# The auxiliary pass of a score tile moved ahead of the excess product

### What is the reference?

```python
def _L0_attn_ref(x, W_Q, b_Q, W_K, b_K, W_V, b_V, W_O, b_O):
    Q = jnp.einsum('btd,hkd->bthk', x, W_Q) + b_Q
    K = jnp.einsum('btd,hkd->bthk', x, W_K) + b_K
    V = jnp.einsum('btd,hkd->bthk', x, W_V) + b_V
    scores = jnp.einsum('bqhk,bshk->bhqs', Q, K) / jnp.sqrt(jnp.asarray(d_head, x.dtype))
    attn = jax.nn.softmax(scores, axis=-1)
    out_h = jnp.einsum('bhqs,bshk->bqhk', attn, V)
    return jnp.einsum('bqhk,hdk->bqd', out_h, W_O) + b_O
...
x = x + _L0_attn_ref(_layernorm(x, axis=-1), ...)
x = x + _L0_ffn_ref(_layernorm(x, axis=-1), L0_ffn_wg, L0_ffn_W, L0_ffn_b)
x = x + _L1_attn_ref(_layernorm(x, axis=-1), ...)      # causal
x = x + _L1_ffn_ref(...)
x = x + _L2_attn_ref(...)
x = x + _L2_ffn_ref(...)
x = x + _L3_attn_ref(...)                              # region mask and key bias
x = x + _L3_ffn_ref(...)
```

### Which lines change?

The first score tile of each row block is split in two functions. The auxiliary pass of both heads is issued first and opens the accumulation; the excess product of the first unit, with its waits, comes behind it; then the three products of Q and K follow, head by head in turn, and close the accumulation. The waits of the score tile (the row of maxima, the free banks) now stand ahead of the excess product.

```diff
+                def shifts(p, k):
+
+                    c, tiles = L.steps[k]
+                    j, q0, _ = tiles[0]
+                    for h2 in range(2):
+                        mm(ps[:, SCA + h2, q0:CH], auxK[head(h2), j * P:(j + 1) * P],
+                           auxQ[p][head(h2), c * CH + q0:(c + 1) * CH], True, False)
+
+                def scores_on_shifts(p, k):
+
+                    c, tiles = L.steps[k]
+                    j, q0, _ = tiles[0]
+                    for m, (kk, qq) in enumerate(((Kh[p], Qh[p]), (Kh[p], Ql[p]), (Kl[p], Qh[p]))):
+                        for h2 in range(2):
+                            ins = mm(ps[:, SCA + h2, q0:CH], kk[head(h2), j * P:(j + 1) * P],
+                                     qq[head(h2), c * CH + q0:(c + 1) * CH], False, m == 2)
+                            if m == 2:
+                                ins.then_inc(s["st_ready"], 1)
+
...
                     c = L.steps[2 * g][0]
-                    if 0 in units:
-                        m, u = units[0]
-                        at_least(pe, s["top_ready"], L.NTOP * m + L.tops_to[u])
-                        excess(m, m % 2, u, MAXB)
                     if g == 0:
                         pe.wait_ge(s["lo_ready"], 8 * n + 8)
...
                     for sl, m, u in L.units_in(x - 1):
                         if sl:
                             pe.wait_ge(s["relu_ready"], L.NR * m + L.relus_to[u] + 1)
-                    scores(n, p, 2 * g, 0)
+                    shifts(p, 2 * g)
+                    if 0 in units:
+                        m, u = units[0]
+                        at_least(pe, s["top_ready"], L.NTOP * m + L.tops_to[u])
+                        excess(m, m % 2, u, MAXB)
+                    scores_on_shifts(p, 2 * g)
                     at_least(pe, s["p_ready"], 2 * (tiles))
```

### What does the profiler show before the change?

The page is one execution under the profiler, slowest core; times in us unless marked ns, Lnnn a source line. Parts: engine busy times, 40 slices in busy tenths (PEclk is TensorE's granted clock), DMA queues, the critical chain, the costliest instruction groups (busy, mean ns, idle before and its releaser), DMA issues.

```text
span 3767.7 us, 66449 instructions
## 1 busy us (share of the span) xinstructions
PE 3593.2 (95%) x24697; PEld 2099.3 (56%) x24697; DVE 2840.2 (75%) x5643; ACT 2347.5 (62%) x4045; POOL 472.3 (13%) x518
## 2 busy tenths in 40 slices
PE   5999999999999977999999997899999999999999
PEld 3555555555555544565566554355555555555655
DVE  6777878878787766777777777577777877878785
ACT  4666666666666635666666653566666666666664
POOL 2000000000000012323322321000000000001000
PEclk9999999999999988999999997899999999999999
DMA  1000000000000000000000000000000000000000
GB/s 49 8 9 11 10 9 10 9 8 13 7 8 10 13 8 3 16 16 13 16 11 16 14 13 6 20 8 9 8 13 7 10 12 8 9 8 11 7 10 15
DMA packets 43641, 43.14 MB, mean 11 GB/s; under 512 B 16210, under 2 KB 30298, under 8 KB 43066
## 3 DMA queue, kind: packets, MB, share of 16 engines
q1 hardware_dynamic: 43322, 38.88, 3.5%
HBM read 36.38 MB, written 1.69 MB: 10 GB/s over the span
## 4 chain that ended last, share of the span: by engine, by line
PE 87%; DVE 6%; ACT 2%; issue 2%; SPq 1%; POOL 1%; DMA 1%; DVEq 0%; POOLq 0%
PE ps L601 83%; DVE over L1416 1%; PE ps L888 1%; PE ps L949 1%; DVE wexp L1416 1%; PE ps L960 1%; SPq L516 1%; DMA auxQ<-mrow 1%; DVE V L1324 0%; DVE stats L1312 0%; DVE acc L1393 0%; PE ps L986 0%; ACT over L1121 0%; ACT wexp L1121 0%; SPq L472 0%
## 5 line engine op out<-in xcount | busy, mean ns | idle before, releaser
L1393 DVE TENSOR_TENSOR acc<-acc,work 128x1024 f32<-128x1024 f32 (+2 forms) x1152 | 1384.0, 1201 | 62.8 <-ACT work L1106 18.5
L601 PE MATMUL ps<-work,V 128*64 128x512 f32 (+3 forms) x5376 | 1232.9, 579 | 0.0
L601 PE MATMUL ps<-Qh,Kh 64*128 64x512 f32 (+3 forms) x2688 | 864.6, 482 | 22.8 <-DMA auxQ<-mrow 9.6
L1103 ACT ACTIVATE work<-ps 128x512 f32<-128x512 f32 (+1 forms) x1344 | 791.5, 589 | 90.0 <-PE ps L601 85.7
L1416 DVE CUSTOM_DVE_ANT_0 over<-ps,over,mpart 128x512 f32<-128x512 f32 (+3 forms) x642 | 423.3, 697 | 501.5 <-PE ps L601 493.4
L1106 ACT ACTIVATE work<-ps 128x512 f32<-128x512 f32 (+1 forms) x1344 | 797.8, 594 | 0.0
L601 PEld LDWEIGHTS ps<-work,V 128*64 128x64 f32 x5376 | 448.4, 137 | 542.0 <-issue 444.5
L601 PE MATMUL ps<-Qh,Kl 64*128 64x512 f32 (+3 forms) x2688 | 734.0, 387 | 0.0
L601 PE MATMUL ps<-Ql,Kh 64*128 64x512 f32 (+3 forms) x2688 | 728.8, 383 | 0.0
L601 PE MATMUL ps<-auxQ,auxK 64*128 64x512 bf16 (+3 forms) x2688 | 722.3, 380 | 0.0
L1088 ACT ACTIVATE over<-ps 128x1024 f32<-128x1024 f32 (+1 forms) x321 | 315.9, 984 | 575.5 <-PE ps L601 575.5
(11 more groups left out here) (197 smaller groups left out, 2921.9 us busy)
## 6 DMA issues: line engine op xcount, KB each, us to landing
rden<-inverse_sums SPq DMA_DIRECT2D x186, 128.0 KB, 2.9
auxQ<-mrow SPq DMA_DIRECT2D x384, 1.0 KB
wqk<-in_wqk SPq DMA_DIRECT2D x24, 128.0 KB, 2.5
dcomp<-rden SPq DMA_DIRECT2D x186, 2.0 KB
wv<-in_wv SPq DMA_DIRECT2D x24, 64.0 KB, 2.3
inverse_sums<-rcomp SPq DMA_DIRECT2D x93, 4.0 KB, 1.3
work<-in_mlp_w SPq DMA_DIRECT2D x1, 1024.0 KB
work<-in_c_aux SPq DMA_DIRECT2D x1, 1024.0 KB, 4.9
```

Source lines behind the costliest of these rows:

```text
L601: return pe.matmul(o, w, m, start=start, stop=stop, skip_group_check=True)
L1103: act.activation(work[:, 2 * e, q0:CH], ps[:, b, q0:CH], ACT.Exp, scale=L.scale)\
L1393: dve.tensor_tensor(o, o, work[:, slots[two]:slots[two] + 2, q0:CH], ALU.add).then_inc(s["acc_ready"], 1)
```

### How fast was the old version?

| what | value |
|---|---|
| profiled execution | span 3767.7 us |
| PE (TensorE) busy | 3593.2 us, 95% |
| DVE (VectorE) busy | 2840.2 us, 75% |
| ACT (ScalarE) busy | 2347.5 us, 62% |
| chain that ended last | PE 87%, DVE 6%, ACT 2% |
| matmuls auxQ,auxK (auxiliary pass) | 2688, 722.3 us busy, 380 ns each |
| matmuls Kd,Qh (excess product) | 1504, 351.4 us busy |
| ACT L1088 (clip of the first unit) | 321, mean 984 ns |
| PE L601 waits for DVE mcol L1416 | 9.6 us in 11 waits |
| PE L601 waits for DMA auxQ<-mrow | 9.6 us in 14 waits, longest 1.1 us |

### Faster or slower?

The kernel now needs 0.79% more time.

The changed kernel took 3799.23 us (median of 4 runs, 3798.11 to 3800.66) against 3769.6 us for the kernel before (median of 4 runs): ratio 1.0079, 95% interval 1.0064 to 1.0093. That is 29.6 us slower. The granted clock is 0.98 of full speed in both profiled executions.

The account below looks back on a forecast made before the run. The prediction took TensorE to set the end, handing work to and from ScalarE with almost no slack. Terms of +47, -10 and +4 us summed to +41 us, giving 3810 us, range 3776 to 3838 us.

Parts of the forecast that it names:

- a later excess product delays the clip: In each block, ScalarE's clip and first four exponentials start about 0.24 us later; the fourth tile has no room for it.
- the clip starts 0.24 us later: At the block's head, one auxiliary matmul pair ahead of the excess product puts the clip back about 0.24 us.
- the block grows by 0.14 us: Fourth tile's second half and second excess product move 0.10 to 0.20 us, say 0.14; over 336 cycles +47 us.
- the auxiliary pass fills waits for VectorE's maxima: Before the excess product, the pass fills at most 0.24 us of each wait; with 11 like waits, about -10 us.
- the lost cover of the wait for the row of maxima: Where that row arrives late by DMA (14 waits), the 0.34 us excess product no longer runs meanwhile: +4 us.
- The strongest way to the other side: Third and fourth tiles' banks absorb the 0.24 us, only filled waits remain: about 3758 us; chance of faster by over 0.2%: 0.12.

### Why was the prediction right in its direction and its range, and where it was mis-sized?

The main cause of the 29.6 us is where the first excess product of each block of score tiles now stands in TensorE's program. ScalarE clips that product before it can turn to its exponentials, which release the banks that TensorE needs later in the block. With the product put back in front of the waits and of the auxiliary pass, and everything else of the change kept, the kernel took 3758.2 us instead of 3799.2 us: the place costs 41.1 us, 37.0 of them in the attention loops of the traces. It has two parts. Moving only the excess product behind the first tile's waits, in the kernel before, cost 17.4 us (3786.3 against 3768.9). The other 23.7 us, if the two add up, are the delay of ScalarE's clip and exponentials behind the auxiliary pass, less the waits for VectorE that the pass fills; no run measured these two apart.

The rest of the change, the new order inside the tile, came out 10.7 us below the kernel before; 6.8 of these lie in the attention loops, and 4.5 in stretches whose code did not change, less 0.7 elsewhere. The two numbers, 41.1 less 10.7, make up the 30.3 us between the changed kernel and the one before by construction, so their sum is no check of its own. In the attention loops alone the trace after is 30.2 us longer than the one before, so the stretches between the loops have no part in the loss.

The forecast was 3810 us (+41 us), slower with a chance of 0.78, in a range of 3776 to 3838 us. The 3799.2 us lie in it, 10.8 us below the forecast, and the sum came that near partly by luck. Point by point:

- That a later excess product delays the clip and, through ScalarE's unbroken run of exponentials, the bank that TensorE waits for in the fourth score tile: right, and shown. Delaying the excess product by one more pair of matmuls made the clip 0.22 us later, the block 0.23 us longer (5.27 to 5.50 us) and the kernel 58.1 us slower.
- That the clip starts 0.24 us later: too much. The clip moved from 0.54 to 0.66 us after the block's start. The distance between pairs of matmuls inside the block, 0.24 us, was taken for a pair put at its head. There the pair put ahead moved the rest by 0.11 us only: before, the first pair (excess) stood 0.34 us ahead of the next one (1021.16 to 1021.50), and with the auxiliary pass in front two pairs stood 0.45 us ahead of the third (1035.78 to 1036.23).
- That the block grows by 0.14 us, within 0.10 to 0.20, in all 336 cycles, +47 us: an ordinary block grew by about 0.1 us, and the causal layer lost nothing in sum (799.0 to 796.4 us) though its blocks grew too. 15 of the 336 blocks have no first excess product at all (321 clips). The full layers alone, 256 cycles at 0.10 us, would make about 26 us, an estimate. This is the term that was most over-sized, by some 21 us.
- That the auxiliary pass fills waits for VectorE's maxima, -10 us: the waits for mpart fell by 7.9 us (29.6 in 32 waits to 21.7 in 24), but those for Kl, which VectorE writes too and which TensorE waits for ahead of its second tile, rose by 6.2 us (3.4 to 9.6). Together they fell by 1.7 us: TensorE met VectorE a little later. The 11 waits for mcol stayed at 9.6 us; they do not stand ahead of this excess product. This term was over-sized, and what it gave in the end no run measured by itself.
- That the lost cover of the wait for the row of maxima costs 4 us: the step that failed most. It counted the 14 waits that the profile showed. The waits that the excess product had hidden whole show nowhere: after the change there were 47 waits instead of 14, and the wait together with what the profile calls issue rose from 16.5 to 35.1 us. The cost was 17.4 us in the kernel where only the product was moved behind the waits, 14.6 of them in the loops of the full layers. With the excess product in its old place at the chunk starts alone, the kernel took 3774.7 us, 24.5 us less than the changed one, and the wait was back at 9.7 us.
- No effect was forecast for the order inside the tile. It gave 6.8 us back in the attention loops, and the kernel with it alone was 10.7 us faster. So the total was close because a loss sized four times too small stood beside a loss and a gain both sized too large and a gain that was left out.

The strongest way to the other side, that the banks have room and the delay of the clip vanishes in it, did not happen: an ordinary block of the first layer grew from 5.18 to 5.29 us in the median.

### What carries over to other kernels?

An instruction that needs nothing of a wait is worth most in front of it: when work is moved behind a wait, count the waits that it has been hiding, by when what is waited for comes (here TensorE could go on 4.99 us after the matmul that starts it), and not the waits that the profile shows. When two engines hand buffers to each other without a gap, the first instruction that the second engine needs belongs at the front of the block, even ahead of work that the first engine could do at once. And a change of two parts is worth taking apart: here the order inside the tile gained (6.8 to 10.7 us) while the move beside it lost 41.1 us. Last, a wait for an engine that shrinks in one place has to be looked for behind it: here 7.9 us fewer for one tile of VectorE came with 6.2 us more for another.

### What did the runs show that was not expected?

- At the head of a block, behind products with V that use all 128 rows, the first pair of matmuls on 64 rows stood 0.34 us ahead of the next when it was float32, and inside the block such pairs follow each other at about 0.23 us. With the bf16 auxiliary pair put first, two pairs took 0.45 us, so the added pair cost 0.11 us and not 0.23. The weight load at the head takes 0.10 us in the trace for bf16 and 0.18 for float32; that this makes the difference was not tested. A further pair put there cost its full 0.22 us.
- Opening the first tile with the auxiliary pass and issuing its heads in turn, with the excess product left in front, made the kernel 10.7 us faster (3758.2 us, ratio 0.997, interval 0.9957 to 0.9982). About 0.07 us of it lies in each block that opens a chunk; 4.5 us lie in stretches whose code did not change, and their cause stays open.
- The causal layer came out 2.6 us shorter under the change (799.0 to 796.4 us). In cycle 7 of its head pairs TensorE waited 1.33 us for VectorE's mpart before; after the change it issues the auxiliary pass first and waits 1.01 us. That these shorter waits are what made up for its longer blocks (5.22 to 5.35 us) was not tested.
